# A post-norm attention and mixture-of-experts layer: rotating Q from PSUM, and routing and final norms moved inside the expert loop

**Profile.** One profiled execution on the slowest core, in us unless ns is written; L12 is line 12 of the kernel. 1 busy time (PEld: TensorE's weight loads), 2 busy tenths in 40 slices (PEclk: granted clock), 3 DMA queues, 4 the chain that ended last, 5 costly groups with the idle time before them and its releaser, 6 DMA issues.

```text
span 8735.0 us, 99338 instructions; the slowest of 8 cores (8717.6 to 8735.0 us)
## 1 busy us (share of the span) xinstructions
PE 8192.8 (94%) x39164; PEld 3739.0 (43%) x39164; DVE 2734.9 (31%) x4786; ACT 1546.0 (18%) x2197; POOL 262.6 (3%) x304
## 2 busy tenths in 40 slices
PE   7788869999999979999999699999999799999997
PEld 3344434444444434444444344444444344444443
DVE  5566632222222232222222322222222322222222
ACT  1233321111111111111111111111111111111111
POOL 0000000000000000000000000000000000000000
PEclk9899989999999989999999899999999899999998
DMA  5333354444344434444344344444444344444342
GB/s 114 76 71 73 68 106 71 74 78 74 71 78 78 74 91 72 73 77 75 71 77 77 87 78 73 72 77 78 71 74 78 78 78 73 72 77 75 71 77 49
DMA packets 411527, 667.76 MB, mean 76 GB/s; under 512 B 75937, under 2 KB 117026, under 8 KB 411074
## 3 DMA queue, kind: packets, MB, share of 16 engines
q0 software_dynamic: 312000, 559.98, 36.8%
q1 hardware_dynamic: 99074, 101.44, 3.8%
HBM read 1187.78 MB, written 33.55 MB: 140 GB/s over the span
## 4 chain that ended last, share of the span: by engine, by line
PE 89%; DVE 5%; issue 2%; DMA 2%; ACT 1%; DVEq 0%; SPq 0%; POOL 0%; ACTq 0%; POOLq 0%
PE psA L277 47%; PE psB L277 41%; PE psC L277 1%; DMA xsl<-xt 1%; DMA b2r<-b 1%; ACT exp_s L468 0%; DVE v_s L789 0%; ACT outst L562 0%; DVE qt_s L431 0%; DVE bst_s L542 0%; DVE rsc_s L425 0%; DVE bst_s L545 0%; DMA cs<-sk 0%; DVE b2b_s L738 0%; DMA xq<-xt 0%
## 5 line engine op out<-in xcount | busy, mean ns | idle before, releaser
L277 PE MATMUL psA<-x2ts,w1g 128*128 128x512 bf16 x16384 | 3617.9, 383 | 0.0
L277 PE MATMUL psB<-w2g,h 128*128 128x512 bf16 x16384 | 3558.4, 379 | 0.1
L782 DVE SCALAR_TENSOR_TENSOR acc<-psB,c_s,acc 128x512 f32<-128x512 f32 x2048 | 1538.0, 751 | 5307.4 <-PE psB L277 5283.1
L277 PEld LDWEIGHTS psA<-x2ts,w1g 128*128 128x128 bf16 x16384 | 1614.8, 99 | 2006.0 <-issue 115.2
L277 PEld LDWEIGHTS psB<-w2g,h 128*128 128x128 bf16 x16384 | 1599.6, 98 | 1938.1 <-issue 43.5
L755 ACT ACTIVATE h<-psA,b_s 128x1024 bf16<-128x1024 f32 x1024 | 1141.0, 1114 | 6018.3 <-PE psA L277 6018.3
L277 PE MATMUL psA<-kt,qt_s 128*128 128x512 bf16 x2048 | 463.6, 382 | 40.5 <-DVE qt_s L431 24.4
L277 PEld LDWEIGHTS psA<-kt,qt_s 128*128 128x128 bf16 x2048 | 197.4, 98 | 291.7 <-issue 74.4
L775 DVE SCALAR_TENSOR_TENSOR acc<-b2b_s,c_s,acc 128x1024 f32<-128x1024 f32 x224 | 286.1, 1277 | 2.9
L271 POOL DMA_DIRECT2D w1g<-w x128 | 111.9, 874 | 3892.1 <-PE psA L277 3797.6
L459 DVE TENSOR_REDUCE mq_s<-psA 128x1 f32<-128x1024 f32 x128 | 156.8, 1225 | 209.5 <-PE psA L277 208.0
(11 more groups left out here) (76 smaller groups left out, 1461.6 us busy)
## 6 DMA issues: line engine op xcount, KB each, us to landing
w1g<-w POOLq DMA_DIRECT2D x128, 2048.0 KB, 13.5
w2g<-w POOLq DMA_DIRECT2D x128, 2048.0 KB, 13.3
xr<-xtok SPq DMA_DIRECT2D x32, 512.0 KB, 3.8
out<-outst SPq DMA_DIRECT2D x32, 512.0 KB, 2.7
cs<-ck SPq DMA_DIRECT2D x32, 256.0 KB, 3.2
xsl<-xt POOLq DMA_DIRECT2D x8, 1024.0 KB, 11.7
cs<-sk SPq DMA_DIRECT2D x32, 256.0 KB, 2.8
cqs<-cq SPq DMA_DIRECT2D x32, 256.0 KB, 4.1
```

The costliest lines, as they stand in the source:

```text
L277: e.matmul(o, l, r, start=st, stop=sp),
L782: e.scalar_tensor_tensor(o, i, s, o, op0=ALU.mult, op1=ALU.add),
```

**Old kernel.**

| | before |
|---|---|
| time, median of 3 runs | 8766.78 us (8734.04 to 9946.66) |
| profiled execution | 8736.79 us, span 8735.0 us |
| TensorE busy | 8192.8 us (94%) |
| VectorE busy | 2734.9 us (31%) |
| ScalarE busy | 1546.0 us (18%) |
| mean granted TensorE clock | 0.966 |
| chain that ended last | PE 89%, DVE 5%, issue 2%, DMA 2%, ACT 1% |

**Task.**

```python
Q = _xpos(X @ W_Q); K = _xpos(X @ W_K, downscale=True); V = X @ W_V
scores = jnp.einsum('bqd,bkd->bqk', Q, K)
p_attn = jax.nn.softmax(scores, axis=-1) * D[None, :, :]      # D = 0.9**|n-m|
attn = jnp.einsum('bqk,bkv->bqv', p_attn, V)
x = _layernorm(x + attn)
logits = jnp.einsum('bsd,de->bse', x, router_w) + router_b    # 8 experts, top 2
topk_scores, topk_idx = jax.lax.top_k(logits, 2)
combine = jnp.einsum('bsk,bske->bse', softmax(topk_scores), one_hot(topk_idx))
for w1, bb1, w2, bb2, c in experts:                           # 1024 -> 4096 -> 1024
    acc = acc + (relu(x @ w1 + bb1) @ w2 + bb2) * c[..., None]
x = _layernorm(x + acc)
```

**Change tried.**

1. The copy of Q from psB to qf_s is dropped; the rotation reads its two halves from psB.
2. The router of super-tile s+1 is emitted in the middle (group 16 of 32) of super-tile s; only that of super-tile 0 stays ahead of the loop.
3. The final norm of each 128-token tile is emitted right behind that tile's last accumulation, in the last group, and not behind all eight.

```diff
-    def qf_evac(t):
-        for do in range(DC):
...
-                       lambda e, o=qf_s[:, do * 128:(do + 1) * 128],
-                              i=psB[:, do * 128:(do + 1) * 128]: e.copy(o, i),
...
     def rot_q(t):
...
-            qe = qf_s[:, pr * 128:(pr + 1) * 128]
-            qo = qf_s[:, (pr + 4) * 128:(pr + 5) * 128]
+            qe = psB[:, pr * 128:(pr + 1) * 128]
+            qo = psB[:, (pr + 4) * 128:(pr + 5) * 128]
...
             S.emit("vector", lambda e, o=t1, a=qe, b=Ct: e.tensor_mul(o, a, b),
-                   reads=[f"qf.{pr}", f"cqs{slot}"], writes=["rsc.1"],
+                   reads=["psB.0", f"cqs{slot}"], writes=["rsc.1"],
...
             qproj(t)
-            qf_evac(t)
             rot_q(t)
...
+    def final_ln(s_, tcl, last_gi):
+        S.emit("vector",
+               lambda e, o=v2_s[:], a=x2ks_s[:, tcl * D:(tcl + 1) * D],
+                      b=acc_s[tcl][:]: e.tensor_add(o, a, b),
+               reads=["x2ks", f"acc{tcl}"], writes=["v2b"])
+        oslot = tcl % 2
...
+        ln_chain("v2b", v2_s, outst_s[oslot], [f"outst{oslot}"], extra_id_waits=extra)
+        row = s_ * SUP + tcl * 128
+        dma("sync", f"outw{oslot}", out_d[row:row + 128, :], outst_s[oslot][:],
+            reads=[f"outst{oslot}"])
...
+        if s_ == 0:
+            router(0)
 
         for ei, (e_, g) in enumerate(gseq):
             gi = s_ * NGI + ei
             slot = gi % 2
+            if ei == NGI // 2 and s_ + 1 < NS:
+                router(s_ + 1)
...
+                if ei == NGI - 1:
+                    final_ln(s_, tcl, gi)
```

More of the change, by code:

```diff
@@ L401, in qproj @@
                    inc=(di == DC - 1))
-    def qf_evac(t):
-        for do in range(DC):
-            if do < 4:
-                S.emit("scalar",
-                       lambda e, o=qf_s[:, do * 128:(do + 1) * 128],
-                              i=psB[:, do * 128:(do + 1) * 128]: e.copy(o, i),
[L409 to L414, removed]
     def rot_q(t):
@@ L425, in rot_q @@
             S.emit("vector", lambda e, o=t1, a=qe, b=Ct: e.tensor_mul(o, a, b),
-                   reads=[f"qf.{pr}", f"cqs{slot}"], writes=["rsc.1"],
+                   reads=["psB.0", f"cqs{slot}"], writes=["rsc.1"],
                    waits=PH_BAR0 if t == 0 else ())
             S.emit("vector", lambda e, o=t2, a=qo, b=St: e.tensor_mul(o, a, b),
-                   reads=[f"qf.{pr + 4}", f"cqs{slot}"], writes=["rsc.2"])
+                   reads=["psB.1", f"cqs{slot}"], writes=["rsc.2"])
             S.emit("vector", lambda e, o=qt_s[:, pr * 128:(pr + 1) * 128], a=t1, b=t2:
@@ L432, in rot_q @@
             S.emit("vector", lambda e, o=t3, a=qo, b=Ct: e.tensor_mul(o, a, b),
-                   reads=[f"qf.{pr + 4}", f"cqs{slot}"], writes=["rsc.3"])
+                   reads=["psB.1", f"cqs{slot}"], writes=["rsc.3"])
             S.emit("vector", lambda e, o=t4, a=qe, b=St: e.tensor_mul(o, a, b),
-                   reads=[f"qf.{pr}", f"cqs{slot}"], writes=["rsc.4"])
+                   reads=["psB.0", f"cqs{slot}"], writes=["rsc.4"])
             S.emit("vector", lambda e, o=qt_s[:, (pr + 4) * 128:(pr + 5) * 128],
@@ L539, in pv, with ln_chain @@
                    inc=(i == nw - 1 and nb == 1))
-    def ln_chain(vkey, vbuf, out_sb, out_keys, extra_reads=()):
+    def ln_chain(vkey, vbuf, out_sb, out_keys, extra_reads=(), extra_id_waits=()):
         S.emit("vector", lambda e, o=bst_s[:, 0:6], i=vbuf[:, 0:512]: e.bn_stats(o, i),
@@ L562, in ln_chain @@
                e.activation(o, i, AF.Identity, bias=b, scale=s),
-               reads=[vkey, "s1.11", "s1.12"] + list(extra_reads), writes=out_keys)
+               reads=[vkey, "s1.11", "s1.12"] + list(extra_reads), writes=out_keys,
+               waits=extra_id_waits)
     def ln_x2(t):
@@ L648, in x2ts_load, with router @@
             waits=PH_BARA + [("x2tw", S.mark("x2tw"))])
[L650 to L661, removed]
+    def router(s_):
+        rpar = s_ % 2
+        rx2t = x2ts_s[rpar]
+        rcc = c_s[rpar]
         for tcl in range(NT):
@@ L665, in build @@
                 mm(psC[:, 0:NE],
-                   x2t[:, di * SUP + tcl * 128: di * SUP + tcl * 128 + 128],
+                   rx2t[:, di * SUP + tcl * 128: di * SUP + tcl * 128 + 128],
                    rwb_s[:, di * NE:(di + 1) * NE],
                    start=(di == 0), stop=(di == DC - 1),
-                   reads=[xk, "rwb"], writes=["psC"], inc=(di == DC - 1))
+                   reads=[f"x2ts{rpar}", "rwb"], writes=["psC"],
+                   inc=(di == DC - 1))
             S.emit("vector", lambda e, o=lg_s[:], a=psC[:, 0:NE], b=rbb_s[:]:
@@ L672, in build @@
                    reads=["psC", "rbb"], writes=["lg"],
-                   waits=PH_BARA if (s_ == 0 and tcl == 0) else ())
+                   waits=PH_BARA if s_ == 0 and tcl == 0 else ())
             m1, m2 = s1_s[:, 0:1], s1_s[:, 1:2]
@@ L705, in build @@
             S.emit("vector",
-                   lambda e, o=cc[:, tcl * NE:(tcl + 1) * NE], i=oh2_s[:], s=g2,
+                   lambda e, o=rcc[:, tcl * NE:(tcl + 1) * NE], i=oh2_s[:], s=g2,
                           b=oh1_s[:]:
                    e.scalar_tensor_tensor(o, i, s, b, op0=ALU.mult, op1=ALU.add),
-                   reads=["oh2", "s1.6", "oh1"], writes=[f"c{par}.{tcl}"])
+                   reads=["oh2", "s1.6", "oh1"], writes=[f"c{rpar}.{tcl}"])
+    def final_ln(s_, tcl, last_gi):
[4 more added lines that the diff above has]
+        oslot = tcl % 2
+        extra = []
+        if s_ == 0 and tcl < 2:
+            extra = [("x2tw", S.mark("x2tw")), ("x2kw", S.mark("x2kw"))]
+        ln_chain("v2b", v2_s, outst_s[oslot], [f"outst{oslot}"], extra_id_waits=extra)
+        row = s_ * SUP + tcl * 128
+        dma("sync", f"outw{oslot}", out_d[row:row + 128, :], outst_s[oslot][:],
+            reads=[f"outst{oslot}"])
+    x2ts_load(0)
+    for s_ in range(NS):
+        par = s_ % 2
+        xk = f"x2ts{par}"
+        x2t = x2ts_s[par]
+        cc = c_s[par]
+        if s_ + 1 < NS:
+            x2ts_load(s_ + 1)
+        dma("sync", "x2ks", x2ks_s[:].rearrange("p (c n) -> p c n", n=D),
+            x2k_d.rearrange("(c p) n -> p c n", p=128)[:, s_ * NT:(s_ + 1) * NT, :],
+            writes=["x2ks"],
+            waits=PH_BARA + [("x2kw", S.mark("x2kw"))])
+        if s_ == 0:
+            router(0)
         for ei, (e_, g) in enumerate(gseq):
```

**Effect.** Run time went up by 1.5%.

The changed kernel is slower: the ratio of its time to that of the kernel before is 1.015, 95% interval 1.0091 to 1.0209. In some executions of either kernel half of the chip or all of it is held at a lower clock; the ratio leaves them out, the others of the changed kernel took 8850.37, 8857.98, 8872.45 and 8918.69 us, and the profiled one (9189.57 us) is such, so it is read on cores 4 to 7 alone, in detail on core 5 of both kernels.

A forecast was written before the change was run, and what follows sets the result against it. TensorE and VectorE were taken to alternate in attention, TensorE to bound the expert stage except at seams. 145 us more less 87 gave 58 more on 8,767; predicted 8,820 us, range 8,760 to 8,900.

The forecast's parts named there:

- 87 in the expert stage: Expert stage: 21 us less at each of three seams and 22 us less at the end, together 87 us less.
- Main cause, attention: Attention, each query tile: P·V, which writes psB, waits for the rotation's last read, starting 4.7 us later; TensorE's later work shifts.
- Size of that term: Attention loop: P·V's 4.7 us later start, over 31 tiles, makes 145 us more.
- 4 for the last norm and 3 for the bias broadcast: 51: Expert seam: phase ends near 44 us, plus these two, 51 us instead of 99.4, so 48 saved.
- three times 21 and 22: Expert stage: net 21 us less at each of three seams, 22 us less at the end.
- Router in the middle: Middle of a super-tile: the moved router costs 8 x (0.36 + 2.82) us plus about 1.5, 27 us.
- comes back whole: Router in mid super-tile: its full 27 us return, since each tile there still waits for the one before.
- The end: End of the kernel, which had eight norms of 5.5 us: 22 us less.
- The way to over 2%: Attention: two score quarters behind P·V's wait also at half clock, 217 us in all, 9,040 us; slower by over 2% 0.07.

**Why the prediction missed.**

The forecast was 58 us more: 145 in attention less 87 in the expert stage, in a range of 8,760 to 8,900 us. Measured were 118 us more on cores 4 to 7 (8,843 against 8,725), and a ratio of the kernels' times of 1.015 (1.0091 to 1.0209). The direction held, the size was half. The forecast of 8,820 us looks nearer than it was, since the 58 us were added to 8,767 us, while three executions of the kernel before took 8,734 to 8,739.

- **Main cause, attention: held.** The prediction said that without the copy P·V must wait for the rotation's last read of psB and that everything behind it on TensorE shifts. It does: TensorE waits 170 us before P·V over 31 tiles, where it waited 20, a tile takes 30.55 us on average instead of 26.4, and the stage is 133 us longer. With the copies of Q alone put back, router and norms still moved, the kernel took 8,718 us, and with Q projected into psA, another PSUM tensor, still without a copy, 8,708 us, against 8,843 as changed. So the main cause of the slowdown is that psB, which P·V writes, is held through the rotation; it is not the read from PSUM.
- **Size of that term: 145 against 133 us, in part by luck.** It was taken as 4.7 us for each of 31 tiles, the shift of P·V in one tile. Two things were left out, and they nearly cancel. The tiles before also held short waits of the scores for rotation and exponential, 43.5 us in all, of which 4.6 are left: 39 us of the shift used up slack that was there. And P·V itself, behind its stop more often at the lower clock, took 155.1 us instead of 125.9, 29 us more.
- **The step that failed: "4 for the last norm and 3 for the bias broadcast: 51".** This is the length it gave to the seam between two super-tiles, from the start of the last down projection to the next up projection. It counted the engines' work there and took the bias row, which the first product behind the seam needs, as present. The first two seams measured 76.3 us, for TensorE stood 29.6 us until the 4 KB row had come through behind two 2 MB loads, and the third 70.8, behind one such load. That wait was hidden before by the router, which the same change took away from there. With the row loaded one expert earlier the seams were 51.5 us, as forecast, and the kernel 74 us faster. So the expert stage gave 16 us and not 87, and 69 of the missing 71 us are this wait. The printed terms of the 87, three times 21 and 22, give 85; that is rounding.
- **Router in the middle: held.** 27 us foreseen, 26 measured. That it "comes back whole" was right for the middle; that its leaving the seams gained as much was not, as they became only 1, 1 and 7 us shorter by it. With the router back at the seam the kernel took 8,769 us, 73 less, and with router and early bias row together 8,771, not less still.
- **The end: held.** From the start of the very last down projection 22 us less were foreseen and 22.8 measured, as nothing has to be loaded there.
- **The way to over 2%: did not happen.** The score quarters ran at full clock (7.07 us for the 32 products of two quarters, before and after). Only P·V was slow behind its stop, which is the 29 us above.

In sum: about 118 us more are 133 in attention less 16 in the expert stage. On one core the latter are -77 at three seams, -23 at the end and +78 for three routers; about 10 us more lie scattered and were not followed. Without the wait for the bias row the expert stage would have given 90, as the run with the row loaded early shows.

**What to carry to other kernels.**

A copy out of PSUM that looks redundant may be what frees the buffer: before dropping it, ask who writes that buffer next and how long the readers now hold it, and if the copy is to go, put the data where the next writer has to wait for the readers anyway. Work that seems to stand in the way at a seam may cover a load, and a block moved as a whole into a loop is not hidden by it; before moving it, follow the queue that feeds the next stage in its own order, small transfers too. Two remedies of one wait are not worth their sum.

**What the runs showed of the hardware.**

- P·V ran at two speeds. Behind a stop of 5.42 us its 14 products took 4.80 us in the changed kernel, one per 0.43 us at first, at a granted clock of 0.56, near the lower level (1.2 GHz). The wait right before it does not decide alone: with Q in psA and a wait of 0.50 us each time they took 4.87 us in one tile and 3.18 in the next, and in the kernel before, behind 0.61 us, 4.87 (clock 0.63) and 3.18 (clock 1.00). Over the stage P·V took 155.1 us in the changed kernel, 125.9 before and 118.6 with Q in psA. The mean granted clock from 700 to 885 us was 0.89 in the changed kernel and 0.94 with the copies back.
- A 4 KB load behind two of 2 MB in the same queue took 17 us from its issue to its use, with the DMA engines full and 305 GB/s moved, and behind one of 2 MB 14.5 us (6994.53 to 7009.01). In both cases it came into use about when the large loads ahead of it had landed.
- VectorE's 128-column fp32 products took the same time with one operand in PSUM (medians 282 and 285 ns) as with both in SBUF (285 and 286 ns).
